# A turn of the rotation loop with decode and the search for terms moved ahead of the first level on DVE, and the gathers moved ahead of the sums on Pool

## The chip, the cores and the metric

The kernel runs on one NeuronCore of one Trainium2 chip. Five engines run their own instruction lists and meet at semaphores: PE (TensorE, matrix products), DVE (VectorE), ACT (ScalarE), POOL (GpSimd, which here also issues indirect gathers from tables in device memory) and SP (DMA). The metric is device microseconds (us) of one execution, the median of the runs.

## The reference

Two residual blocks follow each other. The first applies 106250 plane rotations, one after another, to a 256 x 256 identity matrix (edge e turns rows src[e] and dst[e] by the angle edge_weight[e]) and multiplies the normalized x by the result. The second is an attention over slices. Only the first one matters here:

```python
def step(mat, t):
    i, j, theta = t
    c = jnp.cos(theta)
    s = jnp.sin(theta)
    ri = mat[i]
    rj = mat[j]
    mat = mat.at[i].set(c * ri - s * rj)
    mat = mat.at[j].set(s * ri + c * rj)
    return (mat, None)
mat0 = jnp.eye(ndim, dtype=rots.dtype)
mat, _ = jax.lax.scan(step, mat0, (idx_i, idx_j, rots))
...
x = x + _L0_gnn_ref(_layernorm(x, axis=-1), edge_weight, src, dst)
x = x + _L0_ffn_ref(_layernorm(x, axis=-1)[None], ...)
```

Indices at or above 256 change nothing that is kept, so only a small part of the edges counts.

## The kernel before

The edges phase (to about 96 us) builds two tables in device memory: term_table (a target row, another row and two coefficients per term) and d_table (how far the next counting term is). The rotations phase takes the counting terms in groups of 4 blocks of 127 ranks. A loop (`Fori(0, n)`, on each of PE, DVE, ACT and POOL) makes one turn per group; for these inputs it makes 9 turns. The tokens, slices and output phases follow.

A turn i does, for the group at hand, six levels that double the size of solved triangular pieces. At each level PE makes `t_ps` and `y_ps` (`level_products`, L1068 and L1074), DVE masks y into `y_sb` (`mask_y`, L813), PE makes `s_ps` (`level_growth`, L1083), DVE adds it into the next level (`grow`, L820), and only then can PE begin the next level. Between these PE applies the previous group to the matrix (`apply`: w_ps L1041, m_ps L1053) with copies by ACT. After level 6 PE turns the next group's `lower` (L1060), makes rt_ps (L1110), and DVE begins the next group (`first_level`, L805 to L808), after which `held_ready` lets POOL go on.

The same turn prepares later groups, in pieces put by hand between the mask_y and grow of DVE:
- *decode* of group i+1 (`decode_begin`, `decode_target`, `decode_active`, `decode_end`; L763 to L779): it reads `raw`, the gathered terms, and writes `fresh`;
- *the search* of group i+3 and the term of group i+2: four `compare_rows` (L730), `add_gaps`, `limit_index`, `index_done`, and `find_term` (L755, waits for `gathered_d`) with `find_term_end`;
- *entries* of group i+1: `lower_masks` (L796), then `lower_entries` (L788, L790), which wait for PE's `spread_targets` (target_ps L1029), which waits for ACT's `spread_targets` (L947), which waits for decode;
- *the vectors* of the group at hand: `targets_rows` (L825) and `vectors_rows` (L830).

POOL's list in a turn: `vectors_others` (L693), `gather_terms(i+2)` (four indirect gathers into raw, L684), the two sums that end in `lower` (L712, L717), and last `gather_d(i+3)` (four indirect gathers, L655). Ahead of the loop `gather_first` fetches group 0 block by block, then come `gather_d(1)`, `gather_terms(1)` and `gather_d(2)`. The tiles vt, vt_other, u_next and u_sb are carved out of wt_sb, so the profile prints them as wt_sb.

Of the kernel before, what the change touches and what calls it, by code (L numbers as in the profile page):

```python
# [521 lines left out]
def rotations_phase(nc, v):  # L522
# [30 lines left out]
    with ExitStack() as ctx:  # L553
# [93 lines left out]
        @block.gpsimd  # L647
        def _(pool):


            def gather_d(group):
                pool.wait_ge(index_ready, group + 1)
                pool.sem_inc(gathers_begun, 1)
                for b in range(GB):
                    pool.indirect_dma_start(  # L655
                        out=gathered_d[:, b:b + 1], out_offset=None, in_=d_table[:, :],
                        in_offset=bass.IndirectOffsetOnAxis(ap=index_i[:, b:b + 1], axis=0)
                    ).then_inc(d_gathered, 16)

            def gather_first():  # L660


                pool.wait_ge(index_ready, 1)
                pool.sem_inc(gathers_begun, 1)
                for b in range(GB):
                    pool.indirect_dma_start(
                        out=gathered_d[:, b:b + 1], out_offset=None, in_=d_table[:, :],
                        in_offset=bass.IndirectOffsetOnAxis(ap=index_i[:, b:b + 1], axis=0)
                    ).then_inc(first_gathered[b], 16)
                for b in range(GB):  # L670
                    pool.wait_ge(first_terms, b + 1)
                    pool.sem_inc(gathers_begun, 1)
                    pool.indirect_dma_start(
                        out=raw[:, b, :], out_offset=None, in_=term_table[:, :],
                        in_offset=bass.IndirectOffsetOnAxis(ap=term_i[:, b:b + 1], axis=0)
                    ).then_inc(raw_gathered, 16)

            def gather_terms(group):
                pool.wait_ge(term_ready, group)

                pool.wait_ge(decoded, group)
                pool.sem_inc(gathers_begun, 1)
                for b in range(GB):
                    pool.indirect_dma_start(  # L684
                        out=raw[:, b, :], out_offset=None, in_=term_table[:, :],
                        in_offset=bass.IndirectOffsetOnAxis(ap=term_i[:, b:b + 1], axis=0)
                    ).then_inc(raw_gathered, 16)

            def vectors_others():

                pool.sem_inc(gathers_begun, 1)
                for b in range(GB):
                    last = pool.tensor_scalar(vt_other[:, b, :], iota_row[:, :], held[:, OTHER, b:b + 1],  # L693
                                              held[:, AT_OTHER, b:b + 1], ALU.is_equal, ALU.mult)
                last.then_inc(others_ready, 1)

            n = groups(pool)

            pool.memset(u_next[:, :, :], 0.0).then_inc(u_next_ready, 1)
            pool.memset(rt_sb[:, :, :, :], 0.0).then_inc(rt_ready, 1)  # L700
            gather_first()
            gather_d(1)
            gather_terms(1)
            gather_d(2)
            with pool.Fori(0, n) as i:

                pool.wait_ge(held_ready, i + 1)
                vectors_others()
                gather_terms(i + 2)

                pool.wait_ge(entries_ready, i + 1)
                pool.tensor_tensor(lower_next[:, :, :], lower_next[:, :, :], lower_other[:, :, :],  # L712
                                   ALU.add).then_inc(entries_added, 1)
                pool.wait_ge(entries_added, i + 1)

                pool.wait_ge(gathered, i * UP + UP)
                pool.tensor_tensor(lower[:, :, :], lower_next[:, :, :], lower_mask[:, :, :],  # L717
                                   ALU.mult).then_inc(lower_ready, 1)
                gather_d(i + 3)
            pool.wait_ge(raw_gathered, n * (16 * GB) + 2 * 16 * GB)  # L720
            pool.wait_ge(d_gathered, n * (16 * GB) + 2 * 16 * GB)

        @block.vector
        def _(dve):
            c = Chain(dve, chain)
# [49 lines left out]
            def decode_active():  # L775
                return dve.tensor_tensor(active[:, :], active[:, :], present[:, :], ALU.mult)
# [94 lines left out]
            MARKS = 11  # L871
            with dve.Fori(0, n) as i:
                c.loop(i, MARKS)
                mask_y(i, 1)
                compare_rows(0)
                compare_rows(1)
                grow(i, 1)
                c.mark(decode_begin(i + 1))
                compare_rows(2)
                c.settle()  # L880
                c.mark(decode_target())

                mask_y(i, 2)
                c.settle()
                c.mark(decode_active())
                c.mark(compare_rows(3))
                c.settle()
                decode_end(i + 1)
                grow(i, 2)
                c.mark(find_term(i + 2))  # L890

                dve.wait_ge(lower_ready, i + 1)
                lower_masks(0)
                c.settle()
                find_term_end()
                c.mark(add_gaps())

                mask_y(i, 3)
                c.settle()
                c.mark(limit_index())  # L900
                lower_masks(1)
                c.settle()
                index_done()
                grow(i, 3)
                next_ranks()
                lower_masks(2)
                lower_masks(3)
                dve.wait_ge(targets_done, i + 2)
                lower_entries(0)

                mask_y(i, 4)
                lower_entries(1)
                lower_entries(2)
                grow(i, 4)
                lower_entries(3).then_inc(entries_ready, 1)

                dve.wait_ge(u_ready, i * GB + GB)
                targets_rows(0)

                mask_y(i, 5)  # L920
                targets_rows(1)
                targets_rows(2)
                c.mark(targets_rows(3))
                grow(i, 5)
# [2 lines left out]
                dve.sem_inc(u_next_ready, 1)  # L927
                dve.wait_ge(others_ready, i + 1)
                vectors_rows(0)

                mask_y(i, 6)
                vectors_rows(1)
                vectors_rows(2)
                vectors_rows(3).then_inc(vt_ready, 1)
                grow(i, 6)
# [8 lines left out]
        def _(act):  # L944
# [52 lines left out]
            with act.Fori(0, n) as i:  # L997
                for level in range(1, LEVELS):
                    if level > 1:
                        take_lefts(i, level)  # L1000
                        copy_applied(i, 2 * level - 3)
                    if level == 1:
                        copy_u(i, 0)
                    if level == 2:
                        spread_targets(i + 1)
                        copy_u(i, 1)
                        copy_u(i, 2)
                    if level == 3:
# [15 lines left out]
        def _(pe):  # L1024
# [68 lines left out]
            with pe.Fori(0, n) as i:  # L1093
                for level in range(1, LEVELS):
# [3 lines left out]
                        apply(i, 2 * level - 3)  # L1098
                    level_growth(i, level)
                    apply(i, 2 * level - 2)  # L1100
                    if level == 3:
                        spread_targets(i + 1)
                pe.wait_ge(s_ready, i * LEVELS + LEVELS)
                turn_lower(i + 1)
# [580 lines left out]
```

## Time and profile before

| | |
|---|---|
| median of 3 runs | 704.45 us (703.43 to 708.11) |
| profiled execution, its own time | 704.65 us |
| its span | 702.8 us |
| first mask_y of the loop; of its last turn | 124.47 us; 296.95 us |
| one turn, from mask_y of level 1 to the next turn's | 21.05 us in turns 1 to 8 |
| busy share of the span | PE 81%, DVE 68%, POOL 47%, ACT 46% |

The time of an execution is its span and about 1.9 us around it. A turn begins below with the start of L808, the last instruction of first_level. In the timeline views each row gives start in us, length in us, engine, line, operation, output and inputs, size and how many were merged into the row, and in brackets the idle time before it with what ended it. In the views by source line the three numbers are the shortest, median and longest duration in ns.

### The profile page before, as it was taken

The numbers are of one execution on the slowest core, as the hardware profiler recorded it, in microseconds if no ns is written. First come the engines' busy times: TensorE is split into PE (matmuls) and PEld (weight loads), VectorE is DVE, ScalarE is ACT, GpSimd is POOL, SyncE is SP. The second block draws the span as 40 slices with busy tenths as digits, with TensorE's granted clock in tenths as the row PEclk, the third lists the DMA queues.
The fourth block names the chain that finished last, engine by engine and source line by source line (L and its number), as shares of the span: only waits on it lengthen the run. The fifth ranks groups of instructions, "written<-read, shape, count | busy, mean of one in ns | idle before, by whom it ended". The sixth has DMA issues, their size and how long they took to land. (4 is left out here: it accounts for less than half of the span.)

```text
span 702.8 us, 11278 instructions
## 1 busy us (share of the span) xinstructions
PE 571.5 (81%) x2607; PEld 394.3 (56%) x2607; DVE 480.7 (68%) x1312; ACT 323.1 (46%) x1023; POOL 327.0 (47%) x339
## 2 busy tenths in 40 slices
PE   0816211888888988886689999999999998799997
PEld 0505200676666776664356655555556654588886
DVE  7999956678788778780588778787878774422222
ACT  0304300556666666564265545565555544533332
POOL 1000035877767777760154454545554553296000
PEclk9956755899999999999799999999999999999999
DMA  9935010000000000000000000000000000022222
GB/s 265 251 41 194 0 48 1 3 0 0 1 1 1 1 0 0 1 1 1 0 0 1 0 0 0 0 0 0 0 0 0 0 0 1 0 71 74 73 74 72
DMA packets 12914, 20.70 MB, mean 29 GB/s; under 512 B 4620, under 2 KB 11510, under 8 KB 12650
## 3 DMA queue, kind: packets, MB, share of 16 engines
q1 hardware_dynamic: 9428, 20.42, 10.8%
q0 software_dynamic: 2944, 0.12, 0.6%
q8 instruction: 5, 0.08, 0.0%
q14 instruction: 9, 0.07, 0.0%
q10 hardware_dynamic: 528, 0.00, 0.0%
HBM read 9.89 MB, written 10.65 MB: 29 GB/s over the span
## 5 line engine op out<-in xcount | busy, mean ns | idle before, releaser
L1401 PE MATMUL logit_ps<-wxs,normed_t 128*125 128x512 f32 x200 | 90.2, 593 | 3.0 <-ACT normed_t L1360 3.0
L1417 PE MATMUL zt_ps<-weights,normed 125*128 125x512 f32 x200 | 90.0, 593 | 0.0
L1634 PE MATMUL sum_ps<-q_sb,here 128*125 128x256 f32 x400 | 88.1, 384 | 1.7 <-ACT here L1614 1.7
L1634 PEld LDWEIGHTS sum_ps<-q_sb,here 128*125 128x125 f32 x400 | 76.0, 190 | 13.8 <-ACT here L1614 2.1
L1212 POOL TENSOR_TENSOR deviation<-deviation,minus_half 125x4 f32 (+1 forms) x26 | 26.2, 1009 | 100.8 <-DVE deviation L1271 100.8
L1216 POOL TENSOR_TENSOR logits<-logits,top 125x512 f32<-125x512 f32 x50 | 52.1, 1042 | 42.4 <-DVE top L1288 42.4
L1648 DVE TENSOR_TENSOR done<-sum_ps,x_sb 125x256 f32<-125x256 f32 x50 | 21.2, 424 | 70.0 <-DMA out_x<-done 54.8
L1401 PEld LDWEIGHTS logit_ps<-wxs,normed_t 128*125 128x125 f32 x200 | 37.3, 187 | 51.0 <-issue 49.9
L1343 ACT ACTIVATE logits<-logits 125x512 f32<-125x512 f32 x50 | 31.5, 630 | 56.6 <-POOL logits L1216 56.6
L1614 ACT ACTIVATE here<-wt_sb 128x500 f32 x50 | 30.9, 621 | 55.7 <-PE sum_ps L1634 55.1
L1336 ACT ACTIVATE normed<-x_sb,shift,deviation 125x256 f32 (+1 forms) x50 | 27.3, 593 | 63.2 <-DVE shift L1278 62.4
L1417 PEld LDWEIGHTS zt_ps<-weights,normed 125*128 125x128 f32 x200 | 36.0, 190 | 35.9 <-issue 35.9
L684 POOL DMA_INDIRECT raw<-term_table,term_i x40 | 38.7, 967 | 33.5 <-DVE term_i L758 24.2
L1053 PE MATMUL m_ps<-w_sb,wt_sb 128*128 128x256 f32 x160 | 50.2, 399 | 4.2 <-ACT w_sb L954 2.3
L1379 PE MATMUL rotated_ps<-mat_t,x_t 128*125 128x256 f32 x200 | 49.8, 394 | 3.8 <-DVE deviation L1271 3.8
L1224 POOL TENSOR_TENSOR weights<-logits,total 125x512 f32<-125x512 f32 x50 | 51.2, 1042 | 2.3 <-PE zt_ps L1417 2.3
L1348 ACT ACTIVATE wt_sb<-wt_ps 128x125 f32 (+1 forms) x200 | 51.3, 296 | 0.0
L1379 PEld LDWEIGHTS rotated_ps<-mat_t,x_t 128*125 128x125 f32 x200 | 38.7, 194 | 20.8 <-issue 15.6
L655 POOL DMA_INDIRECT gathered_d<-d_table,index_i x44 | 44.0, 1000 | 12.0 <-issue 11.6
L1287 DVE TENSOR_TENSOR logits<-logit_ps,bias_bc 125x512 f32<-125x512 f32 x50 | 34.5, 691 | 20.5 <-PE logit_ps L1401 20.5
L1041 PE MATMUL w_ps<-m_sb,rt_sb 128*128 128x256 f32 x160 | 45.1, 406 | 3.2 <-ACT m_sb L959 2.2
L1348 ACT ACTIVATION_READ_ACCUMULATOR wt_sb<-wt_ps (+1 forms) x200 | 46.1, 232 | 0.0
(240 smaller groups left out, 1224.5 us busy)
## 6 DMA issues: line engine op xcount, KB each, us to landing
out_x<-done SPq DMA_DIRECT2D x50, 125.0 KB
x_sb<-in_x SPq DMA_DIRECT2D x1, 5600.0 KB
term_table<-wt_sb SPq DMA_DIRECT2D x1, 2975.0 KB
gathered_d<-d_table,index_i POOLq DMA_INDIRECT x48, 2.5
d_table<-wt_sb SPq DMA_DIRECT2D x1, 743.8 KB
raw<-term_table,term_i POOLq DMA_INDIRECT x44, 2.3
x_sb<-in_x SPq DMA_DIRECT2D x1, 650.0 KB
wt_sb<-in_L_ffn_W_x SPq DMA_DIRECT2D x1, 512.0 KB
```

The source lines that it names most:

```text
L655: pool.indirect_dma_start(out=gathered_d[:, b:b + 1], out_offset=None, in_=d_table[:, :], in_offset=bass.IndirectOffsetOnAxis(ap=index_i[: ...
L684: pool.indirect_dma_start(out=raw[:, b, :], out_offset=None, in_=term_table[:, :], in_offset=bass.IndirectOffsetOnAxis(ap=term_i[:, b:b + ...
L1041: last = pe.matmul(w_ps[:, b % 2, :], rt_sb[:, h, b, :], m_sb[:, h, :], start=(h == 0), stop=(h == K2 - 1))
L1053: pe.matmul(m_ps[:, h, :], u_sb[:, b, h * P:(h + 1) * P], w_sb[:, :], start=False, stop=True, skip_group_check=True).then_inc(m_done, 1)
L1216: pool.tensor_tensor(heads(logits[:, j, :]), heads(logits[:, j, :]), top[:, j, :].unsqueeze(2).to_broadcast([TP, H, G]), ALU.subtract).the ...
L1224: pool.tensor_tensor(heads(weights[:, j, :]), heads(logits[:, j, :]), total[:, j, :].unsqueeze(2).to_broadcast([TP, H, G]), ALU.mult).then ...
L1287: link(dve.tensor_tensor(logits[:, j, :], logit_ps[j][:, :], bias_bc[0:TP, :], ALU.add))
L1348: last = act.activation(wt_sb[:, q * 2 + j, k, :], wt_ps[j][:, k * TP:(k + 1) * TP], ACT.Copy, accum_out=norm_part[:, k, bass.ds(q * 2 + j ...
L1379: last = pe.matmul(rotated_ps[:, j, :], x_t[:, m % SLOTS, j, k * TP:(k + 1) * TP], mat_t[:, k, :], start=(k == 0), stop=(k == K2 - 1))
L1401: last = pe.matmul(logit_ps[j][:, :], normed2_t[:, j, k * TP:(k + 1) * TP], wxs[:, k, :], start=(k == 0), stop=(k == K2 - 1))
L1417: last = pe.matmul(zt_ps[k][:, :], normed2[:, m % SLOTS, j, k * P:(k + 1) * P], weights[:, j, :], start=False, stop=True, skip_group_check ...
L1634: last = pe.matmul(sum_ps[j][:, :], here[:, j, k, :], q_sb[:, k, :], start=(k == 0), stop=(k == PAIRS - 1))
```

## The change

All of it is in the loop of the rotations; what stands ahead of the loop is the same before and after. On DVE decode moves from levels 1 and 2 to the head of the turn, ahead of the first mask_y; find_term and the last two compares move to between mask_y(1) and grow(1); the rest of the search, the masks and the entries move up by about half a level to a level; targets and vectors are split two and two around mask_y instead of one and three. On POOL gather_d(i+3) moves ahead of the two sums. ACT's spread_targets moves from level 2 to the head of level 1, PE's from the end of level 3 to the end of level 2.

```diff
@@ POOL
                 gather_terms(i + 2)
+                gather_d(i + 3)
...
                 pool.tensor_tensor(lower[:, :, :], lower_next[:, :, :], lower_mask[:, :, :],
                                    ALU.mult).then_inc(lower_ready, 1)
-                gather_d(i + 3)
@@ DVE
+                c.link(decode_begin(i + 1))
+                c.mark(decode_target())
+                compare_rows(0)
+                c.settle()
+                c.mark(decode_active())
+                compare_rows(1)
+                c.settle()
+                decode_end(i + 1)
+
                 mask_y(i, 1)
-                compare_rows(0)
-                compare_rows(1)
-                grow(i, 1)
-                c.mark(decode_begin(i + 1))
+                c.mark(find_term(i + 2))
                 compare_rows(2)
                 c.settle()
-                c.mark(decode_target())
...
+                find_term_end()
+                c.mark(compare_rows(3))
+                grow(i, 1)
+
+                dve.wait_ge(lower_ready, i + 1)
                 c.settle()
...
                 dve.wait_ge(u_ready, i * GB + GB)
                 grow(i, 4)
                 targets_rows(0)
+                targets_rows(1)
 
                 mask_y(i, 5)
-                targets_rows(1)
                 targets_rows(2)
                 c.mark(targets_rows(3))
                 grow(i, 5)
@@ ACT
                     if level == 1:
+                        spread_targets(i + 1)
                         copy_u(i, 0)
                     if level == 2:
-                        spread_targets(i + 1)
@@ PE
-                    if level == 3:
+                    if level == 2:
                         spread_targets(i + 1)
```

On DVE, the head of the loop before: the first mask_y (L813) stands first, and decode (L763 to L766) comes behind grow (L820).

```order
L872 ISA
L813 TENSOR_TENSOR y_sb<-y_ps,same_square 128x256
L730 SCALAR_TENSOR_TENSOR look,look_sum<-row_start,rank,row_gap 128x124 x2
L819 ISA
L820 TENSOR_TENSOR s_level<-s_level,s_ps 128x64x2x2
L762 ISA
L763 TENSOR_SCALAR present<-rank,row_start 128x4
L765 COPY fresh<-raw 128x4
L766 TENSOR_SCALAR second<-raw 128x4
```

The same place in the changed kernel, up to the first grow:

```order
L763 TENSOR_SCALAR present<-rank,row_start 128x4
L765 COPY fresh<-raw 128x4
L766 TENSOR_SCALAR second<-raw 128x4
...
L779 TENSOR_TENSOR fresh<-raw,active 128x4x2
L812 ISA
L813 TENSOR_TENSOR y_sb<-y_ps,same_square 128x256
L754 ISA
L755 TENSOR_TENSOR term_f<-index_f,gathered_d 128x4
L730 SCALAR_TENSOR_TENSOR look,look_sum<-row_start,rank,row_gap 128x124
L60 REGISTER_ALU
L758 TENSOR_SCALAR term_i<-term_f 128x4
```

The wait for raw and the whole decode now stand ahead of the first mask_y, and the wait for gathered_d (ahead of L755) stands ahead of the first grow.

On POOL, the body of the loop as a difference (the sums L712 and L717 of before are L713 and L718 in the changed file):

```order
 L684 DMA raw<-term_table,term_i 128x4 x4
-L712 TENSOR_TENSOR lower_next<-lower_next,lower_other 128x512
-L716 ISA
-L717 TENSOR_TENSOR lower<-lower_next,lower_mask 128x512
 L652 REGISTER_ALU
 L655 DMA gathered_d<-d_table,index_i 128x1 x4
+L713 TENSOR_TENSOR lower_next<-lower_next,lower_other 128x512
+L717 ISA
+L718 TENSOR_TENSOR lower<-lower_next,lower_mask 128x512
```

Four gathers now stand between the gathers of terms and the sums that end in lower.

On DVE at levels 5 and 6, as a difference: L825 is targets_rows, L830 vectors_rows.

```order
 L820 TENSOR_TENSOR s_level<-s_level,s_ps 128x8x2x16
-L788 TENSOR_SCALAR lower_next<-target_ps,fresh 128x128
-L790 TENSOR_SCALAR lower_other<-target_ps,fresh 128x128
-L917 ISA
-L825 TENSOR_SCALAR wt_sb<-iota_row,held 128x256
+L825 TENSOR_SCALAR wt_sb<-iota_row,held 128x256 x2
 L812 REGISTER_ALU
 L813 TENSOR_TENSOR y_sb<-y_ps,same_square 128x256
-L825 TENSOR_SCALAR wt_sb<-iota_row,held 128x256 x3
+L825 TENSOR_SCALAR wt_sb<-iota_row,held 128x256 x2
```

The last entries (L788, L790) have gone ahead of this grow, and two targets instead of three stand between mask_y and grow of level 5.

## Rows read from the trace of the kernel before

**Rows 1.** Windows, turns 0 and 1: length, busy of each engine, clock, DMA.

```profile
128.72:149.63 20.91, 18.02 (x104) 14.04 (x103) 15.90 (x43) 11.25 (x33) 17.76 (x18) 0.91 0.03 2
149.63:170.68 21.05, 19.02 (x117) 14.67 (x116) 16.19 (x56) 13.27 (x39) 15.53 (x15) 1.00 0.01 1
```

**Rows 2.** Timeline of PE: where each level of a turn begins, then lower.

```profile
211.90 0.38 PE L1068 MATMUL t_ps<-ident,s_level 128*128 128x128 f32 x2
...
214.88 0.38 PE L1068 MATMUL t_ps<-ident,s_level 128*128 128x128 f32 x2
...
217.45 0.44 PE L1068 MATMUL t_ps<-ident,s_level 128*128 128x128 f32 x2
...
220.74 0.39 PE L1068 MATMUL t_ps<-ident,s_level 128*128 128x128 f32 x2
...
223.71 0.44 PE L1068 MATMUL t_ps<-ident,s_level 128*128 128x128 f32 x2
...
227.75 0.44 PE L1068 MATMUL t_ps<-ident,s_level 128*128 128x128 f32 x2 [1.50 <-DVE s_level L820]
...
230.67 0.66 PE L1060 MATMUL s_ps<-ident,lower 128*128 128x128 f32 x4
```

**Rows 3.** Timeline of DVE in the same turn.

```profile
211.00 0.62 DVE L808 TENSOR_TENSOR s_level<-s_level,ident 128x256 f32<-128x256 f32 x1
212.77 0.42 DVE L813 TENSOR_TENSOR y_sb<-y_ps,same_square 128x256 f32<-128x256 f32 x1 [1.14 <-PE y_ps L1074]
...
224.97 2.40 DVE L825 TENSOR_SCALAR wt_sb<-iota_row,held 128x256 f32<-128x256 f32 x3
...
232.04 0.62 DVE L808 TENSOR_TENSOR s_level<-s_level,ident 128x256 f32<-128x256 f32 x1
```

**Rows 4.** Timeline of POOL in the same turn.

```profile
211.43 4.83 POOL L693 TENSOR_SCALAR wt_sb<-iota_row,held 128x256 f32<-128x256 f32 x4
218.74 1.03 POOL L684 DMA_INDIRECT raw<-term_table,term_i  x1 [2.48 <-DVE term_i L758]
...
224.38 1.31 POOL L712 TENSOR_TENSOR lower_next<-lower_next,lower_other 128x512 f32<-128x512 f32 x1 [0.86 <-DVE lower_other L790]
225.85 1.37 POOL L717 TENSOR_TENSOR lower<-lower_next,lower_mask 128x512 f32<-128x512 f32 x1 [0.17 <-POOL lower_next L712]
```

**Rows 5.** Timeline of DVE ahead of the loop and in turn 0.

```profile
112.10 0.23 DVE L763 TENSOR_SCALAR present<-rank,row_start 128x4 f32<-128x4 f32 x1 [2.28 <-DMA raw<-term_table,term_i]
...
113.10 0.17 DVE L779 TENSOR_TENSOR fresh<-raw,active 128x8 f32<-128x8 f32 x1
...
126.55 0.22 DVE L763 TENSOR_SCALAR present<-rank,row_start 128x4 f32<-128x4 f32 x1
...
132.22 0.17 DVE L755 TENSOR_TENSOR term_f<-index_f,gathered_d 128x4 f32<-128x4 f32 x1 [1.38 <-DMA gathered_d<-d_table,index_i]
...
142.17 1.15 DVE L830 SCALAR_TENSOR_TENSOR wt_sb<-wt_sb,held 128x256 f32<-128x256 f32 x1
```

**Rows 6.** Timeline of POOL ahead of the loop and in turn 0.

```profile
125.54 0.94 POOL L655 DMA_INDIRECT gathered_d<-d_table,index_i  x1 [0.30 <-issue]
...
129.28 0.94 POOL L655 DMA_INDIRECT gathered_d<-d_table,index_i  x1 [0.30 <-issue]
...
135.42 1.03 POOL L684 DMA_INDIRECT raw<-term_table,term_i  x1 [0.17 <-issue]
...
141.67 1.37 POOL L717 TENSOR_TENSOR lower<-lower_next,lower_mask 128x512 f32<-128x512 f32 x1 [0.18 <-POOL lower_next L712]
```

**Rows 7.** By source line: shortest, median and longest duration in ns.

```profile
L825 DVE TENSOR_SCALAR wt_sb<-iota_row,held x36: 340/371/1957, 138.7 to 310.2; 128x256 f32<-128x256 f32 x36
L830 DVE SCALAR_TENSOR_TENSOR wt_sb<-wt_sb,held x36: 471/477/1152, 142.2 to 314.0; 128x256 f32<-128x256 f32 x36
L730 DVE SCALAR_TENSOR_TENSOR look<-row_start,rank,row_gap x48: 336/342/403, 98.0 to 300.3; 128x124 f32<-128x124 f32 x48
L655 POOL DMA_INDIRECT gathered_d<-d_table,index_i x44: 940/947/1198, 111.1 to 315.6; - x44
```

More of the change, by code:

```diff
@@ L873, in _ @@
                 c.loop(i, MARKS)
+                c.link(decode_begin(i + 1))
[6 more added lines that the diff above has]
+                decode_end(i + 1)
                 mask_y(i, 1)
-                compare_rows(0)
-                compare_rows(1)
-                grow(i, 1)
-                c.mark(decode_begin(i + 1))
+                c.mark(find_term(i + 2))
                 compare_rows(2)
                 c.settle()
-                c.mark(decode_target())
-                mask_y(i, 2)
+                find_term_end()
+                c.mark(compare_rows(3))
+                grow(i, 1)
+                dve.wait_ge(lower_ready, i + 1)
                 c.settle()
[L885 to L892, printed above, removed]
+                c.mark(add_gaps())
                 lower_masks(0)
[L894 to L898, printed above, removed]
                 c.settle()
@@ L903, in _ @@
                 index_done()
-                grow(i, 3)
+                mask_y(i, 2)
                 next_ranks()
@@ L907, in _ @@
                 lower_masks(3)
+                grow(i, 2)
                 dve.wait_ge(targets_done, i + 2)
                 lower_entries(0)
+                mask_y(i, 3)
+                lower_entries(1)
+                grow(i, 3)
+                lower_entries(2)
                 mask_y(i, 4)
-                lower_entries(1)
-                lower_entries(2)
-                grow(i, 4)
                 lower_entries(3).then_inc(entries_ready, 1)
                 dve.wait_ge(u_ready, i * GB + GB)
+                grow(i, 4)
                 targets_rows(0)
+                targets_rows(1)
                 mask_y(i, 5)
-                targets_rows(1)
                 targets_rows(2)
@@ L929, in _ @@
                 vectors_rows(0)
+                vectors_rows(1)
                 mask_y(i, 6)
-                vectors_rows(1)
                 vectors_rows(2)
```

## The prediction

> **What bounds the kernel now.** The change touches the loop of the rotations alone, some 190 of the 703 us, so I read the loop turn by turn. The windows come first: turn 0 takes 20.91 us at a granted clock of 0.91, every later one 21.05 us at 1.00, with PE busy for 19.02 us of turn 1 and no other engine for more than 16.2 [rows 1]. PE is the fullest engine but is not full: the timeline of PE tells where the 2 us go. I count from the start of L808 (211.00). PE begins level 1 at 0.90, level 2 at 3.88, level 3 at 6.45, level 4 at 9.74, level 5 at 12.71, level 6 at 16.75, lower at 19.67, and the next L808 starts at 21.04 [rows 2, 3]. The steps are 2.98, 2.57, 3.29, 2.97, **4.04**, 2.92 and 1.37. The step of level 5 has the one open stall: PE waits 1.50 us for grow [rows 2]. The timeline of DVE shows why: three targets_rows take 2.40 us ahead of that grow [rows 3], although one alone takes 0.34 [rows 7]. They run beside POOL's two sums, 224.38 to 227.22 [rows 4], and end 0.15 us after the second. So an instruction of this kind is held while such a sum runs.
>
> **The change, part by part.** Only positions change; no instruction is added or removed.
>
> *Level 5.* Two targets now follow grow(4), two follow mask_y(5), and POOL does four more gathers ahead of the sums. Its sums then begin at 0.43 + 4.83 (L693) + 0.17 + 4.77 (gathers of terms: 125.54 to 130.22 is 4.68 for four, and the first of a batch takes 1.03) + 0.30 + 4.68 (gather_d) = 15.18 instead of 13.38 [rows 4, 6]. The targets are over by about 14.5, so they are not held, and the step falls from 4.04 to that of level 2, the other step with no product of the matrix in front of grow: 2.57. Gain 1.47.
>
> *Level 3.* Its step is 0.31 longer than those of levels 1 and 4, which carry the same product. What level 3 has besides is PE's spread_targets and, on ACT, the copies that stand behind spread_targets. Both move up a level, on ACT behind level 1's copies, where ACT waits anyway; on PE they may take back up to 0.3 in level 2, where PE waits for grow in any case. I take -0.31 and +0.05.
>
> *Level 1.* Decode now stands ahead of mask_y. Undisturbed it takes 1.17 us, and the instruction behind it can follow after 1.09 [rows 5]. DVE is free 0.54 after the start of L808 (0.62 less the 0.08 by which its instructions overlap). DVE idles 1.14 us there today [rows 3], which hides most of it. The two compares cost nothing if they only fill the waits between the links of decode, and 0.68 if they fill none [rows 7]: mask_y begins between 1.63 and 2.31, against 1.77 now. I take 1.97, +0.20, since there are three such waits to fill. The wait for raw costs nothing in a steady turn: its gathers are issued by 10.2 of the turn before.
>
> *The chain of levels alone* then reaches lower at 0.90 + 3.18 + 2.62 + 2.98 + 2.97 + 2.57 + 2.92 = 18.14, and the next L808 at 19.51.
>
> *POOL is late next.* gather_d stands ahead of the sums, so lower is ready only at 15.18 + 2.84 = 18.02, or 18.27 if one gather takes its longest, 1.20 [rows 7]. With the hand-over to PE that is a tie with 18.14: a turn of 19.5 to 19.75.
>
> *The hold moves from targets to vectors.* The vectors_rows come at about 15.1 and 15.5 and, behind mask_y(6), from 16.2: now they run beside the sums (15.18 to 18.02). The one vectors_rows that met a sum took 1.15 us instead of 0.48 and ended 0.28 after that sum [rows 5, 6, 7]. If the second waits for the first sum and the third for the second sum, the third ends at 18.30, the fourth at 18.70, grow(6) at 19.03; PE starts lower at 19.1 and L808 at 20.45. If only the fourth is held it is 0.4 less; with a slow gather 0.25 more. Ends: 19.5 (nobody held) and 20.7. I take 20.4, near the upper end, because the row that shows the pair is a held one. So a steady turn gains 21.05 - 20.4 = **0.65 us**, and there are 8: -5.2 us.
>
> *Turn 0 pays.* Ahead of the loop nothing changes, so the gathers for groups 1 and 2 come when they do now. raw of group 1 is there by 126.55 at the latest [rows 5], which puts the first mask_y at about 128.0 instead of 124.47. Then find_term waits for gathered_d until 132.22, as it does now [rows 5]; the last of these gathers starts only at 129.28 [rows 6]. Today that wait stands ahead of level 3; now it stands ahead of grow(1). With two compares and L758 behind it (0.7), grow(1) begins at 132.9 and PE's level 2 at 133.4. The rest of the turn, 20.4 - 4.08 = 16.3, gives the next L808 at 149.7. POOL says 135.42 + 4.77 + 0.30 + 4.68 + 2.84 = 148.0 for lower and, with the hold, 150.4. Today that L808 starts at 149.63 - 1.77 = 147.9 [rows 1, 3]. So turn 0 loses 1.8 to 2.5 us. PE idles more in it, and it already has some 3.8 us at the lower level of the clock (a share of 0.91 of 20.91 us, at 1.2 instead of 2.4 GHz) [rows 1]; as much again would cost up to 1.9 us. I take **+3.0**, bounds 1.8 and 6.
>
> *Sum:* 704.65 (the profiled execution, 0.2 above the median) + 3.0 - 5.2 = **702.5 us**. With 1% (7 us) as what a measurement tells from no change, this is no change.
>
> **A rule against the change.** In steady turns the compares L730, with two inputs in SBUF, run beside L693, which also reads SBUF (it fills 211.43 to 216.26 [rows 4]). They take 342 ns at the median and 403 at the longest, over 48 [rows 7]: they are not held. The Trainium skill, page "SBUF — State Buffer", section "Who interferes with whom", says that a VectorE instruction with two SBUF inputs and a GpSimd instruction that reads SBUF exclude each other, and that the second to issue blocks fully until the first has finished. For the vectors and targets beside the sums the trace agrees (1.15 and 2.40 us); for the compares beside L693 it does not, so I let the measurement decide and charge decode no hold. By the rule, decode would be held at each L693, and the sum would be that of the fourth rival.
>
> **The rivals.**
> 1. *The vectors are not held.* POOL's sums and DVE's vectors may interleave, as one targets_rows now slips in between the two sums. Then a turn takes 19.6 and turn 0 loses about 2.4: 704.65 + 2.4 - 8 x 1.45 = 695.5, faster. Against it stands the held row; for it, that this row is a single one.
> 2. *The fourth targets_rows is caught behind the last gather and the first sum.* The longest L825, 1.96 us [rows 7], shows that one can lose more than a whole sum. This decides from about 0.5 us on by which DVE is later, against POOL, than I place it (14.2; the last gather starts at 14.24). Then it ends at 16.6 with the first sum, level 6 begins at 17.05 instead of 15.22, the vectors meet the second sum (0.6 more), lower starts at 20.6 and L808 at 21.95: +0.9 a turn, 704.65 + 3.0 + 7.2 = 714.9, slower.
> 3. *Turn 0 stays at the lower clock throughout.* Half of PE's 19.0 busy us more at most: 702.5 + 9.5 = 712. Today's turn 0 has a mean of 0.91 in spite of its waits [rows 1], which speaks against it.
> 4. *Decode is held by L693.* If its two-input instructions each wait for the L693 that runs, mask_y(1) waits for the last of them, 5.26 instead of 1.97. L808 then comes at 22.8: 704.65 + 3.0 + 8 x 1.75 = 721.7. The 48 compares speak against it.
>
> That the change does not do what it says is excluded by the order of the instructions.
>
> **How the numbers follow.** My forecast gets 0.71, rival 1 0.13, rival 2 0.08, rival 3 0.05, rival 4 0.03. The forecast's own span, from 0.35 to 1.1 us gained a turn and 1.8 to 6 lost in turn 0, is 698 to 708; all of it lies within 1%. So faster by over 1% has 0.13, within 1% 0.71, slower by over 1% 0.16. To hold 8 in 10 the range reaches half into rival 1 and a little above the forecast: 696.5 to 709.
>
> **What would show it.** Steady turns, mask_y to mask_y, of 20.1 to 20.7 us; PE's wait of 1.50 us for grow(5) gone, and targets_rows at 0.34 each; vectors_rows of 0.8 to 1.5 us beside the sums, and PE waiting for grow(6) or lower; mask_y(1) 1.6 to 2.3 after L808; in turn 0 one long wait of DVE for gathered_d ahead of the first grow, up to 132.2. The prediction is wrong if steady turns stay at 21 or fall to 19.6, or if the first turns run at a lower clock for more than some 8 us.

## The result, and the profile after

The changed kernel takes **710.27 us** (median of 10 runs, 709.26 to 712.06) against 704.56 us (703.03 to 708.11) for the kernel before on the same chip: a ratio of 1.008, 95% interval 1.0062 to 1.0098. It is slower by 5.7 us, and outside the range of the prediction. The profiled execution takes 711.12 us (span 709.3). Both spans cut at the same instructions, in us:

| | before | predicted change | after | change |
|---|---|---|---|---|
| start to the loop's first L808 | 122.22 | 0 | 122.78 | +0.56 |
| turn 0, L808 to L808 | 25.79 | +3.0 | 29.67 | +3.88 |
| the eight other turns | 168.24 | -5.2 | 167.81 | -0.43 |
| to the end of the matrix copy (L942) | 18.47 | 0 | 18.48 | 0 |
| from there to the end | 368.13 | 0 | 370.58 | +2.45 |
| span | 702.8 | -2.2 | 709.3 | +6.5 |

So the gain of the steady turns is nearly missing, turn 0 pays what was foreseen and a little more, and 2.5 us come from where nothing was changed.

**A steady turn after.** Seven turns last 20.85 to 20.88 us and one 21.72, against 21.05. First the windows (length, busy us and instructions of PE, PEld, DVE, ACT, POOL, granted clock, DMA share, GB/s): turn 0, one steady turn, and the end of the span behind the matrix copy. The first two answer to [rows 1], but start at L808: the first window of [rows 1] is not the whole of turn 0, which begins 6.5 us earlier and lasts 25.79 us before, at a granted clock of 0.80 and not 0.91.

```profile
122.78:152.45 29.67, 20.92 (x106) 16.34 (x107) 18.47 (x57) 12.04 (x35) 21.52 (x21) 0.78 0.03 2
236.79:257.65 20.86, 18.47 (x118) 14.74 (x117) 17.78 (x57) 13.25 (x38) 15.62 (x14) 1.00 0.02 1
338.70:709.30 370.60, 351.67 (x1358) 230.02 (x1358) 227.99 (x615) 174.41 (x629) 163.62 (x177) 0.98 0.06 17
```

Now DVE in the turn of the second window, from the timeline; it answers to [rows 3]. Count from L808 at 236.79.

```profile
236.79 0.63 DVE L808 TENSOR_TENSOR s_level<-s_level,ident 128x256 f32<-128x256 f32 x1
...
238.53 0.57 DVE L730 SCALAR_TENSOR_TENSOR look<-row_start,rank,row_gap 128x124 f32<-128x124 f32 x1
...
239.10 0.41 DVE L813 TENSOR_TENSOR y_sb<-y_ps,same_square 128x256 f32<-128x256 f32 x1
...
248.82 0.61 DVE L825 TENSOR_SCALAR wt_sb<-iota_row,held 128x256 f32<-128x256 f32 x2
...
250.38 0.61 DVE L825 TENSOR_SCALAR wt_sb<-iota_row,held 128x256 f32<-128x256 f32 x2
251.26 0.42 DVE L820 TENSOR_TENSOR s_level<-s_level,s_ps 128x256 f32<-128x256 f32 x1 [0.28 <-PE s_ps L1084]
251.60 2.47 DVE L830 SCALAR_TENSOR_TENSOR wt_sb<-wt_sb,held 128x256 f32<-128x256 f32 x2
253.99 0.41 DVE L813 TENSOR_TENSOR y_sb<-y_ps,same_square 128x256 f32<-128x256 f32 x1
254.33 1.56 DVE L830 SCALAR_TENSOR_TENSOR wt_sb<-wt_sb,held 128x256 f32<-128x256 f32 x2
255.81 0.41 DVE L820 TENSOR_TENSOR s_sb<-s_level,s_ps 128x256 f32<-128x256 f32 x1
```

The four targets_rows (L825) now take 0.61 a pair: the stall ahead of grow(5) is gone. The four vectors_rows (L830) take 2.47 and 1.56 a pair, where a free pair takes 0.87. One by one they take 0.48, 2.07, 1.16 and 0.47. POOL in the same turn, to be set beside [rows 4], says what they stand beside:

```profile
237.11 5.24 POOL L693 TENSOR_SCALAR wt_sb<-iota_row,held 128x256 f32<-128x256 f32 x4 [3.99 <-DVEq L939]
242.52 1.17 POOL L684 DMA_INDIRECT raw<-term_table,term_i  x1 [0.16 <-issue]
...
251.54 0.94 POOL L655 DMA_INDIRECT gathered_d<-d_table,index_i  x1 [0.30 <-issue]
252.50 1.28 POOL L713 TENSOR_TENSOR lower_next<-lower_next,lower_other 128x512 f32<-128x512 f32 x1
253.94 1.27 POOL L718 TENSOR_TENSOR lower<-lower_next,lower_mask 128x512 f32<-128x512 f32 x1 [0.17 <-POOL lower_next L713]
```

The second vector begins at 251.99, 0.51 before the first sum begins, and ends at 254.06, 0.28 after that sum. mask_y(6) stands behind it. The third begins in the second sum and ends at 255.49, again 0.28 after it. PE shows what that does to level 6 and to the turn:

```profile
249.17 0.38 PE L1069 MATMUL t_ps<-ident,s_level 128*128 128x128 f32 x2
...
251.74 0.44 PE L1069 MATMUL t_ps<-ident,s_level 128*128 128x128 f32 x2
...
256.27 0.66 PE L1061 MATMUL s_ps<-ident,lower 128*128 128x128 f32 x4 [0.67 <-DVE s_sb L820]
```

Level 5 to level 6 is 2.57 us now; it was 4.04 in [rows 2]. From level 6 to lower it is 4.53; it was 2.92. Level 6 is reached 1.8 us earlier than before, and only 0.2 of it is left at lower.

**Turn 0 after.** Two rows of DVE carry it; between them mask_y(1) stands at 128.62, and grow(1) follows at 133.48.

```profile
127.24 0.23 DVE L763 TENSOR_SCALAR present<-rank,row_start 128x4 f32<-128x4 f32 x1 [3.84 <-DMA raw<-term_table,term_i]
...
132.19 0.16 DVE L755 TENSOR_TENSOR term_f<-index_f,gathered_d 128x4 f32<-128x4 f32 x1 [3.15 <-DMA gathered_d<-d_table,index_i]
...
145.15 2.33 DVE L825 TENSOR_SCALAR wt_sb<-iota_row,held 128x256 f32<-128x256 f32 x2
```

decode waits for raw and find_term for gathered_d, each with a level behind it. In the third row the fourth targets_rows is caught behind the first sum (2.07 us), which the second rival expected of every turn. Of the steady turns the one of 21.72 us has it too, with the third targets_rows (1.77 us), and PE waits for grow(5) in it:

```profile
229.96 2.04 DVE L825 TENSOR_SCALAR wt_sb<-iota_row,held 128x256 f32<-128x256 f32 x2
...
232.38 0.44 PE L1069 MATMUL t_ps<-ident,s_level 128*128 128x128 f32 x2 [1.06 <-DVE s_level L820]
```

### The profile page after: what moved, and what is told of

Its sections match the earlier page's. It is cut to its first block and busy times, and to the rows that moved or that the text cites. A ratio compares the mean times of both kernels' runs of the same rounds, so it can differ in the third digit from the quotient of the medians.

```text
span 709.3 us, 11287 instructions
## 1 busy us (share of the span) xinstructions
PE 573.0 (81%) x2607; PEld 397.9 (56%) x2607; DVE 491.3 (69%) x1312; ACT 324.0 (46%) x1023; POOL 328.1 (46%) x339
## 3 DMA queue, kind: packets, MB, share of 16 engines
q1 hardware_dynamic: 9428, 20.42, 10.4%
## 5 line engine op out<-in xcount | busy, mean ns | idle before, releaser
L1402 PE MATMUL logit_ps<-wxs,normed_t 128*125 128x512 f32 x200 | 91.9, 603 | 3.4 <-ACT normed_t L1361 3.4
L693 POOL TENSOR_SCALAR wt_sb<-iota_row,held 128x256 f32<-128x256 f32 x36 | 46.8, 1307 | 24.7 <-DVEq L939 24.6
L1054 PE MATMUL m_ps<-w_sb,wt_sb 128*128 128x256 f32 x160 | 51.8, 410 | 3.3 <-ACT w_sb L955 2.3
L1084 PE MATMUL s_ps<-y_sb,t_sb 128*128 128x128 f32 x216 | 38.4, 302 | 16.0 <-DVE y_sb L813 15.8
L1084 PEld LDWEIGHTS s_ps<-y_sb,t_sb 128*128 128x128 f32 x216 | 29.6, 194 | 33.6 <-DVE y_sb L813 33.1
L655 POOL DMA_INDIRECT gathered_d<-d_table,index_i x44 | 41.9, 953 | 13.4 <-issue 13.4
```

What stands on the lines that cost most here:

```text
L655: pool.indirect_dma_start(out=gathered_d[:, b:b + 1], out_offset=None, in_=d_table[:, :], in_offset=bass.IndirectOffsetOnAxis(ap=index_i[: ...
L1054: pe.matmul(m_ps[:, h, :], u_sb[:, b, h * P:(h + 1) * P], w_sb[:, :], start=False, stop=True, skip_group_check=True).then_inc(m_done, 1)
L1084: last = pe.matmul(s_ps[:, two * P:(two + 1) * P], t_sb[:, two, :], y_sb[:, two, :], start=True, stop=True)
L1402: last = pe.matmul(logit_ps[j][:, :], normed2_t[:, j, k * TP:(k + 1) * TP], wxs[:, k, :], start=(k == 0), stop=(k == K2 - 1))
```

## The experiments

Times are medians; each ratio is to the kernel before, run on the same chip. "Turn" is a steady turn from L808 to L808. Each diff is against the changed kernel.

**x1_pool_back: POOL's list as it was.**

```diff
                 gather_terms(i + 2)
-                gather_d(i + 3)
...
                                    ALU.mult).then_inc(lower_ready, 1)
+                gather_d(i + 3)
```

> The changed kernel with POOL's list alone put back: gather_d(i+3) is again behind the two sums; DVE, PE and ACT stay in the new order. Theory (hold): in steady turns the gain of level 5 was given back at level 6, because the sums now run beside vectors_rows, which are held (2.07 and 1.16 us instead of 0.48). With the sums back at 11.7 to 14.5 us after L808 they meet targets_rows 0 and 2 instead, each held once, and the vectors are free: a steady turn of 19.7 to 20.0 us instead of 20.87, vectors_rows at 0.48, time about 701 us. Rival (head): the turn lost its gain at its head, where decode stands ahead of mask_y(1); then a turn stays at 20.6 us or more and the time at 709 to 710 us. Turn 0 (L808 to L808, 29.7 us in the changed kernel, 25.8 before) keeps most of its loss under both: 28 to 29.5.

698.81 us, ratio 0.9907 (0.988 to 0.9935): faster than both. The turn is 20.08 us, turn 0 29.52. With the sums early again the vectors are nearly free (one of four takes 0.79). The sums wait for the entries and for ACT, and gather_d behind them ends only in the next turn, so that L693 starts 1.45 us after L808 (0.32 in the changed kernel). From its timeline:

```profile
244.09 1.27 POOL L712 TENSOR_TENSOR lower_next<-lower_next,lower_other 128x512 f32<-128x512 f32 x1 [0.74 <-DVE lower_other L790]
246.40 1.40 POOL L717 TENSOR_TENSOR lower<-lower_next,lower_mask 128x512 f32<-128x512 f32 x1 [1.04 <-ACT lower_left L967]
...
251.97 1.04 POOL L655 DMA_INDIRECT gathered_d<-d_table,index_i  x1 [0.30 <-DVEq L939]
```

What is left of a hold stands at the head of the turn (here the same turn, L808 at 231.62; rows of POOL, DVE and PE): beside L693 a compare takes 0.88 us and find_term 0.73.

```profile
233.07 5.23 POOL L693 TENSOR_SCALAR wt_sb<-iota_row,held 128x256 f32<-128x256 f32 x4
...
233.46 0.88 DVE L730 SCALAR_TENSOR_TENSOR look<-row_start,rank,row_gap 128x124 f32<-128x124 f32 x1
...
234.69 0.73 DVE L755 TENSOR_TENSOR term_f<-index_f,gathered_d 128x4 f32<-128x4 f32 x1
...
234.82 0.71 PE L1084 MATMUL s_ps<-y_sb,t_sb 128*128 128x128 f32 x4 [1.16 <-DVE y_sb L813]
```

PE waits 1.16 us for mask_y(1), and level 1 lasts 4.01 us (3.30 in the changed kernel, 2.98 before). Behind level 2 PE waits for nothing until lower. So the new order of DVE, PE and ACT alone gains; POOL's move costs 12.5 us on top of it (+5.7 us against -6.8, each set against the kernel before on its own chip).

**x2_old_head: POOL's move and the two-and-two split, with the old head of DVE, ACT and PE** (decode behind grow(1), find_term behind grow(2), masks and entries half a level to a level later, as in the kernel before).

```diff
-                c.link(decode_begin(i + 1))
-                c.mark(decode_target())
+                mask_y(i, 1)
                 compare_rows(0)
...
+                grow(i, 2)
+                c.mark(find_term(i + 2))
```

> The kernel before with two parts of the change alone: gather_d(i+3) ahead of the sums on POOL, and targets and vectors split two and two around mask_y. Decode, the search and spread_targets stay in the order of before. Hold theory: the vectors meet the sums as in the changed kernel, a steady turn of 20.5 to 20.9 us. Head theory: with decode off the head the turn falls below 20.3 us. Turn 0 (L808 to L808): if its loss comes from decode's wait for raw and find_term's wait for gathered_d ahead of mask_y(1) and grow(1), it returns to 26 to 27 us; if it comes from POOL, which begins its list late behind gather_d(2) and now reaches the sums four gathers later, it stays at 28 us or more. Time 705 to 707 us under the first, 708 to 709 under the second.

730.38 us, ratio 1.0369 (1.034 to 1.0397), turn 23.76. Neither theory had this. POOL tells why:

```profile
263.07 1.28 POOL L713 TENSOR_TENSOR lower_next<-lower_next,lower_other 128x512 f32<-128x512 f32 x1
...
268.03 4.88 POOL L693 TENSOR_SCALAR wt_sb<-iota_row,held 128x256 f32<-128x256 f32 x4 [2.25 <-DVEq L938]
276.64 1.05 POOL L684 DMA_INDIRECT raw<-term_table,term_i  x1 [3.73 <-DVE term_i L758]
```

With the old head POOL waits 3.73 us for term_i; four more gathers behind that wait put the sums 19.1 us into the turn, and PE does not begin lower before 21.98. The two moves belong together: gather_d can stand ahead of the sums only because find_term moved up. The vectors run ahead of the sums here and take 0.48 us at most. Its four L693, with fewer compares beside them, take 1.27, 1.22, 1.21 and 1.21 us (1.27, 1.25, 1.33 and 1.42 in the changed kernel).

**x3_vectors_first: all targets ahead of mask_y(5), two vectors ahead of grow(5), two behind it.**

```diff
-
-                mask_y(i, 5)
                 targets_rows(2)
                 c.mark(targets_rows(3))
-                grow(i, 5)
...
+                mask_y(i, 5)
...
                 vectors_rows(1)
-
-                mask_y(i, 6)
+                grow(i, 5)
                 vectors_rows(2)
```

> The changed kernel with DVE's vectors moved ahead of the sums: all four targets_rows before mask_y(5), vectors_rows 0 and 1 between mask_y(5) and grow(5), 2 and 3 right behind grow(5). POOL's list stays as changed. Hold theory: nobody is held, vectors_rows stay at 0.48 us, mask_y(6) comes about 1 us earlier, and POOL's lower (18.4 us after L808) sets the end: a steady turn of 19.8 to 20.1 us, time about 701 to 702 us. Rival (the chain of levels or POOL's list alone set the 20.87): the turn stays at 20.6 us or more, time 709 to 710.

705.47 us, ratio 1.0006 (0.9981 to 1.003), turn 20.28. Three vectors are free, the fourth is caught:

```profile
247.03 0.87 DVE L830 SCALAR_TENSOR_TENSOR wt_sb<-wt_sb,held 128x256 f32<-128x256 f32 x2
247.92 0.42 DVE L820 TENSOR_TENSOR s_level<-s_level,s_ps 128x256 f32<-128x256 f32 x1
248.25 2.48 DVE L830 SCALAR_TENSOR_TENSOR wt_sb<-wt_sb,held 128x256 f32<-128x256 f32 x2
```

The hold follows the place of the vectors against the sums, not their number.

**x4_term_after: find_term and the last compare behind grow(1).**

```diff
                 mask_y(i, 1)
-                c.mark(find_term(i + 2))
                 compare_rows(2)
+                grow(i, 1)
+                c.mark(find_term(i + 2))
+                c.mark(compare_rows(3))
                 c.settle()
                 find_term_end()
-                c.mark(compare_rows(3))
-                grow(i, 1)
```

> The changed kernel with find_term, its end and compare 3 moved from ahead of grow(1) to behind it; decode stays at the head. It concerns turn 0, where find_term waits for gathered_d until 132.2 us. Theory (the wait ahead of grow(1) is what turn 0 pays with): grow(1) of turn 0 begins 3 us earlier, and the turn (L808 to L808) falls from 29.7 to 28 us or less; time about 708.5 us. Rival (POOL's late list sets the end of turn 0): grow(1) earlier, but the turn stays within 0.5 us of 29.7; time about 710. Steady turns stay at 20.87 us under both.

714.71 us, ratio 1.0144 (1.0114 to 1.0175). Turn 0 falls to 28.13, 1.5 us less, as the theory of turn 0 said. The steady turns were expected to stay and do not: 21.45 to 22.3 us, since the vectors meet the sums differently: two of the four are held in each turn (1.8 to 2.0 and 1.5 us). By source line their median lies halfway between a free and a held one:

```profile
L830 DVE SCALAR_TENSOR_TENSOR wt_sb<-wt_sb,held x36: 468/983/1970, 143.8 to 322.3; 128x256 f32<-128x256 f32 x36
```

**y3_psum_input: vectors_rows with one of its two tensors in PSUM.** It reads `target_ps` in place of the row of others, so the other rows are left out of the result; the instruction's size and place stay.

```diff
-                return dve.scalar_tensor_tensor(vt[:, b, :], u_next[:, b, :], held[:, AT_TARGET, b:b + 1],
-                                                vt_other[:, b, :], ALU.mult, ALU.add)
+                return dve.scalar_tensor_tensor(vt[:, b, :].rearrange("p (a n) -> p a n", a=2),
+                                                u_next[:, b, :].rearrange("p (a n) -> p a n", a=2),
+                                                held[:, AT_TARGET, b:b + 1], target_ps[:, 0:2, :],
+                                                ALU.mult, ALU.min)
```

> The changed kernel with one operand of vectors_rows exchanged: it reads target_ps (in PSUM) in place of vt_other (in SBUF), and takes the minimum instead of the sum. The second rows of the rotations are left out by this, so the matrix is another one; the count, size and place of all instructions and all waits stay. Hold theory (vectors_rows is held because it reads two tiles in SBUF beside POOL's gather and sums): the vectors take 0.6 us or less each, mask_y(6) comes at about 15.9 us after L808 instead of 17.2, POOL's lower (18.4) sets the end, and a steady turn takes 19.8 to 20.1 us instead of 20.87; time about 702 us. Rival (POOL's list, or something else late in the turn, holds DVE whatever the operands are): the vectors still show 1 to 2 us and the turn stays at 20.6 or more, time 709 to 710.

699.2 us, ratio 0.9922 (0.9898 to 0.9946), turn 19.92. All 36 are free:

```profile
L830 DVE SCALAR_TENSOR_TENSOR wt_sb<-wt_sb,held,target_ps x36: 470/475/476, 147.7 to 308.1; 128x256 f32<-128x256 f32 x36
```

The sums stand where they stood (15.71 us into the turn), so what holds the vectors is their second SBUF input, and it costs 0.95 us a turn. (The edit also takes the minimum in place of the sum and splits the row in two; no run tests these alone.) The Trainium skill, page "SBUF — State Buffer", section "Who interferes with whom", has this rule: DVE's second SBUF input goes through an interface shared with GpSimd. Here the trace agrees with its number, 0.476 us at the longest against 2.085. From 20.87 to 19.92 is what this hold is worth; what is left hangs on POOL, whose sums still end late and let lower begin at 18.57:

```profile
250.24 0.63 PE L1063 MATMUL s_ps<-ident,lower 128*128 128x128 f32 x4 [0.63 <-POOL lower L718]
```

A second tensor in SBUF is not the only way to be held: in turn 0 of this run the fourth targets_rows, which reads one tensor in SBUF and its scalars, still takes 2.07 us beside the first sum.

**y4_early_term: x1, and ahead of the loop the first find_term moves in front of DVE's own sums,** so that the gathers for group 1 start earlier.

```diff
+            link(find_term(1))
+            find_term_end()
...
-            link(find_term(1))
-            find_term_end()
```

> The kernel with POOL's list put back (gather_d behind the sums), and ahead of the loop find_term(1) moved from behind the sums of DVE to ahead of them, which lets the gathers of terms for group 1 and of gathered_d for group 2 be issued some 1.9 us earlier. Theory (turn 0 pays with the waits for raw ahead of mask_y(1) and for gathered_d ahead of grow(1)): turn 0 (L808 to L808) falls from 29.5 to 27.5 to 28 us, steady turns stay at 20.1, time about 697 us. Rival (turn 0 pays with the lower clock and POOL's late list): turn 0 stays above 29.

**697.79 us**, ratio 0.9905 (0.988 to 0.9929). Turn 0 takes 25.99 us, 3.5 less than in x1, and decode starts at 125.24 instead of 127.24 (the changed kernel's value); find_term no longer waits beyond 130.19:

```profile
125.24 0.23 DVE L763 TENSOR_SCALAR present<-rank,row_start 128x4 f32<-128x4 f32 x1 [2.58 <-DMA raw<-term_table,term_i]
...
130.19 0.17 DVE L755 TENSOR_TENSOR term_f<-index_f,gathered_d 128x4 f32<-128x4 f32 x1 [3.14 <-DMA gathered_d<-d_table,index_i]
```

Counted from L808 the two waits end 1.0 and 1.3 us earlier than in x1, and turn 0 spends 12.8 us at the lower clock against 15.7 in x1, so that the waits alone are not shown to be the 3.5 us. Of the 3.5 us of the profile only 1.0 shows between the medians of x1 and y4, and their intervals overlap, so that y4 is faster than x1 is not shown.

**y2_both_turn0: y4 with the edit of x4.** 

> As the kernel with find_term(1) moved ahead, and in the loop find_term, its end and compare 3 behind grow(1). Theory: the wait for gathered_d no longer stands ahead of grow(1), turn 0 falls by another 1 to 1.5 us to 26.3 to 27 us; in steady turns POOL's list, which has no gap in this order, sets 20.1 us and hides that DVE comes 0.3 us later; time about 696 us. Rival (DVE 0.3 us later is held longer, as it was in the changed kernel with find_term behind grow(1)): steady turns grow to 20.5 or more, time 699 or more.

700.17 us, ratio 0.9935 (0.9914 to 0.9956). Turn 0 25.73, but turn 20.56, as the rival had it: find_term, held beside L693 (0.71 us), now stands ahead of mask_y(2), for which PE waits. The sums come later too (12.95 us into the turn, 12.47 in x1), but PE does not wait for lower: the second sum ends at 246.13, 2.45 us before PE takes it.

```profile
236.37 0.71 PE L1084 MATMUL s_ps<-y_sb,t_sb 128*128 128x128 f32 x4 [0.88 <-DVE y_sb L813]
...
248.58 0.60 PE L1061 MATMUL s_ps<-ident,lower 128*128 128x128 f32 x4
```

**z2_after_early: the changed kernel with the early find_term alone.** 

> The changed kernel (POOL's list as changed) with find_term(1) ahead of the loop moved ahead of DVE's sums, and nothing else. It prices turn 0 in the changed kernel. Theory: turn 0 (L808 to L808) falls from 29.7 to about 26.3 us, as it fell from 29.5 to 26.0 with POOL's list put back; steady turns stay at 20.87; time about 707 us. Rival (with the gathers ahead of the sums POOL's list, not the waits, sets turn 0's end): turn 0 falls by less than 2 us, time about 709.

709.03 us, ratio 1.007 (1.0049 to 1.009). Turn 0 falls by 2.8 us to 26.88, the median by 1.2. Counted from L808 the two waits end 1.4 and 1.2 us earlier, and turn 0 spends 9.8 us at the lower clock instead of 12.9. The profiled execution, 705.15 us, is the fastest of the six.

**z1_all_ahead: z2 with all targets ahead of mask_y(5) and all vectors between mask_y(5) and grow(5).**

```diff
-                mask_y(i, 5)
                 targets_rows(2)
...
+                mask_y(i, 5)
...
-                mask_y(i, 6)
                 vectors_rows(2)
                 vectors_rows(3).then_inc(vt_ready, 1)
+                grow(i, 5)
+
+                mask_y(i, 6)
```

> As that kernel, with all four targets_rows ahead of mask_y(5) and all four vectors_rows between mask_y(5) and grow(5), so that nothing with two tiles in SBUF is issued beside POOL's last gather and sums. grow(5) comes 0.7 us later. Hold theory: the vectors take 0.48 us each, POOL's lower (18.4 us after L808) sets the end, a steady turn takes 19.9 to 20.0 us as with the operand in PSUM; with turn 0 at about 26 the time is about 696 us. Rival (grow(5) 0.7 later costs the chain of levels that much): a turn of 20.3 us or more, time 699 or more.

703.09 us, ratio 0.9966 (0.9948 to 0.9983). The steady turn is 19.94, as expected. Turn 0 is not: 31.86 us instead of about 26. DVE reaches the vectors late there, and the sums of POOL, which is on time (144.44 to 147.16), hold the first two of them (1.69 and 1.51 us):

```profile
143.98 0.41 DVE L813 TENSOR_TENSOR y_sb<-y_ps,same_square 128x256 f32<-128x256 f32 x1
144.32 3.91 DVE L830 SCALAR_TENSOR_TENSOR wt_sb<-wt_sb,held 128x256 f32<-128x256 f32 x4
148.16 0.41 DVE L820 TENSOR_TENSOR s_level<-s_level,s_ps 128x256 f32<-128x256 f32 x1
150.20 0.42 DVE L813 TENSOR_TENSOR y_sb<-y_ps,same_square 128x256 f32<-128x256 f32 x1 [1.63 <-PE y_ps L1074]
```

grow(5) waits for them, and behind that wait PE runs 3.4 us at its lower clock level. An order that is right for a steady turn is wrong for a turn in which DVE starts late. It is not the edit that makes DVE late here: the clock stays at the lower level until 138.2 (130.9 in z2), and level 5 begins at 143.08 instead of 140.52, ahead of everything that the edit moves. What turn 0 of this order takes at the clock of z2 no run shows.

**y1_again: the changed kernel once more, unedited.** 

> The changed kernel itself, profiled once more. In the first profile two parts of the difference lie outside the steady turns and turn 0: a stretch at the lower clock in turn 4 (a turn of 21.7 instead of 20.9 us) and 370.6 us from the end of the loop's copy to the end of the span, where the kernel before takes 368.1. If they belong to the change they recur; if they are of that execution, the stretch lies elsewhere or is missing and the tail is again near 368. Turn 0 near 29.7 us and steady turns of 20.87 us recur under both.

One run, 712.0 us. The parts recur: turn 0 29.85, end of the matrix copy to the end 370.59, steady turn 20.87 with three longer ones (21.66, 21.16 and 21.78), each touched by one of two stretches of 3.4 us at the lower clock; in the first and the last a targets_rows is caught (2.06 and 2.12 us).

## Why the prediction was wrong, step by step

The sum was 702.5; the profiled execution took 711.12, 8.6 us more: 3.8 in the eight steady turns, 0.9 in turn 0, 0.85 in the one turn with a fall of the clock, 2.45 behind the loop and 0.6 ahead of it; the last three I had at nothing. The steps:

- *Level 5, right.* 2.57 predicted, 2.57 measured; the targets are unheld, as said.
- *Level 3, right.* Its step is 2.77 (2.98 predicted, 3.29 before), level 2's 2.63 (2.62 predicted). Level 4's fell as well, to 2.78, which I had not foreseen, so PE came to level 6 at 14.95 instead of 15.22.
- *Level 1.* mask_y(1) begins at 2.31, my upper bound, not at the 1.97 that I took; 0.23 of the difference is one compare that took 0.57 us beside L693 instead of 0.34. PE's level 2 still comes at 4.20 against 4.08.
- *POOL is late next: right in kind, wrong in size.* **This is the step that failed for the steady turns.** I put the sums at 15.18; they begin at 15.71. L693 took 5.24 instead of 4.83 and the eight gathers 9.96 instead of 9.75. That L693 stretches while decode and compares run beside it is what I had set aside in the paragraph on the rule against the change: the hold is not the full one of rival 4, but it is there, on both sides and in pieces. The compares of [rows 7] were the wrong witness: in the trace of before L772, one instruction of decode, takes 0.66 to 0.68 us beside L693 in seven of the eight steady turns, against 0.28 otherwise. x2, with fewer compares there, supports it (4.88), and in x1 a compare takes 0.88; no run isolates it.
- *The hold moves to the vectors, right.* Second, third, end 0.28 after a sum, as predicted. Since all behind it hangs on the end of the second sum, POOL's 0.53, less 0.13 for shorter sums, comes through whole: the turn is 20.87, not 20.4. Eight turns: 3.8 us of the 8.6. y3 confirms the mechanism, and x1 that POOL's move brings it.
- *Turn 0, right in cause.* +3.88 against +3.0, inside the bounds. What came on top of the two waits are the caught targets_rows (145.41 to 147.49) and 2.5 us more at the lower clock (12.9 us of turn 0 against 10.4 before). The 3.8 us that I had there, and the length of 20.91 in my first paragraph, are of a window that leaves out the first 6.5 us of the turn; rival 3 was argued away with the same 0.91. x4 takes find_term's wait out of grow(1)'s way and wins 1.5 us of turn 0; z2 starts the gathers earlier and wins 2.8.
- *The clock in steady turns, not foreseen.* One turn of the profile is 0.85 us longer, with the granted clock at 0.50, its lower level, at its start (the windows of 210 to 222):

```profile
210.00:214.20 4.20, 2.56 (x16) 1.71 (x15) 3.62 (x5) 1.84 (x6) 2.45 (x2) 1.00 0.01 0
214.20:217.60 3.40, 3.40 (x19) 3.40 (x18) 2.99 (x14) 0.60 (x2) 2.21 (x2) 0.50 0.00 0
217.60:222.00 4.40, 4.32 (x26) 3.21 (x24) 2.96 (x16) 3.81 (x11) 3.93 (x5) 1.00 0.00 0
```

  Ahead of the fall PE waited twice in one level, for the late mask_y(6) and for grow(6) behind the held vectors:

```profile
211.87 0.71 PE L1084 MATMUL s_ps<-y_sb,t_sb 128*128 128x128 f32 x4 [0.97 <-DVE y_sb L813]
...
213.68 0.68 PE L1061 MATMUL s_ps<-ident,lower 128*128 128x128 f32 x4 [0.67 <-DVE s_sb L820]
214.17 3.58 PE L1111 MATMUL rt_ps<-s_sb,wt_sb 128*128 128x128 f32 x16
```

  The stretch makes level 5 begin 1.29 us later, the targets_rows then meet the first sum, and level 6 begins 2.35 us later; the vectors are nearly free in return, and 0.85 is left at lower. Two such turns are in y1 (21.66 and 21.78) and two in z2 (21.74 and 21.66). Why that turn fell and the seven alike did not is open.
- *Behind the loop, not foreseen and open.* I let nothing change there; the profile has +2.45 us. Both executions spend 13.9 us of that part at the lower clock, but in other places (near its start one stretch of 10.2 us before, three of 3.4 after). Over the twelve profiles this part, the same code in all, takes 366.6 to 370.6 us; the changed kernel has 370.58 and 370.59, z2, with the same loop, 366.59. The four profiles with the stretches of before (before, x1, x2 and x4) take 368.10 to 368.14. So a few us there hang on where the clock falls. What in the loop sets that no run here tells.

Of the rivals, the second was seen in turn 0 and in the turn behind the fall of the clock, the first (vectors not held) not at all, and its turn of 19.6 is near what y3 measures with the hold taken away (19.92). Without the turn at the lower clock and the part behind the loop the execution would have taken 711.12 - 0.85 - 2.45 = 707.8 us, inside the range. The measured change, 0.8%, is still within the 1% on which the forecast set most of its chance; the range had no room for the clock, in steady turns or behind the loop.

What the change did, in one line: its part on DVE, PE and ACT is worth -6.8 us (x1 against before), and gather_d ahead of the sums takes back 12.5 (from -6.8 to +5.7, each against before on its own chip), nearly all of it through the vectors (y3, with that move in place, is at -5.9). Of the turns of the profiles alone the same comparison gives 0.8 us a turn for x1 and 0.95 for y3, 6.3 and 7.6 us over eight; the rest of both gains lies mostly in the turn behind the fall of the clock, in the part behind the loop and, in x1, in one turn of 19.22, and is as open as that.

## What to carry to other kernels

When work of POOL moves, look at which DVE instructions with two SBUF inputs will then run beside its arithmetic: 0.48 us became 2.07 here, and the instruction stood ahead of the critical mask_y. Look at the instructions with one tensor in SBUF too: targets_rows was held as long. Give an instruction with two SBUF inputs one PSUM input, or move it out of the stretch, before reordering whole lists. Check an order that suits the steady turn in the first turn too, where the engines stand differently against each other, and price a chain that hangs on POOL with its stretched durations, not with the undisturbed ones.

## What the runs showed of the hardware that was not expected

- A vectors_rows that began 0.51 us ahead of a sum, so that it would have ended 0.03 us before it if free, was held to 0.28 us after the sum (2.07 us). That the gather beside which it began had a part in this is not shown: in x1 vectors_rows that begin 0.65 us into a gather, with another gather behind it, take 0.47. A targets_rows that begins 0.59 us into such a gather is held, to 0.11 us after its end (0.47 us instead of 0.34, x4).
- Beside POOL's L693 the hold is partial and goes both ways: a compare takes 0.57 us in the changed kernel and 0.88 in x1 instead of 0.34, and the four L693 5.24 instead of 4.83.
- The granted clock fell to 0.50 within steady turns, for 3.4 us at a time: once in eight turns of the changed kernel, and seven times in eight turns of x2, whose PE waits 2.44 us for lower (the turn at 267.71).
- The same code behind the loop took 366.6 to 370.6 us in twelve profiles. That is as much as most of the edits here are worth, so a gain of that size in one profile need not show in the median: turn 0 of y4 is 3.5 us shorter than that of x1, and the medians differ by 1.0.
